# A decoder layer in float32: order of loads, weight splits and row normalisation in the first projection stage

## The chip, the cores and the metric

The kernel runs on one core of one Trainium2 chip. The metric is the device time of one execution in microseconds (us); lower is better. The core has a matrix engine (PE, with its weight loads listed apart as PEld), a vector engine (DVE), a scalar engine (ACT), a general engine (POOL), and a queue engine (SP) that issues all DMA transfers of the stage discussed here.

## The reference, cut to what matters

`x` has 4 sequences of 512 tokens with 1024 channels each, all float32. The layer adds self-attention, cross-attention over a context, and a routed feed-forward block:

```python
x = x + attn(layernorm(x), wq, wk, wv, wo)        # causal, rotary embedding on q and k
x = x + cross_attn(layernorm(x), ctx, ctx, mask)
x = x + ffn(layernorm(x), ...)
```

The change touches only the first step of the first line: `layernorm(x)` (mean and variance over 1024 channels, epsilon 1e-5, no gain) and the three products with `wq`, `wk` and `wv`.

## The kernel before, in words

The program is a chain of stages a to e written by hand: for each engine there is one list of instructions in a fixed order, and semaphores order the engines among each other. Stage a (`stage_a`) normalises `x` and makes q, k and v; b is the self-attention, c and d the cross-attention, e the feed-forward part. Each stage takes over where the one before ends.

**How stage a is tiled.** The 2048 tokens are 16 tiles of 128 rows, in two halves of `HT` = 8 tiles. The weights are 6 column blocks of 512; a half runs through all 6, so there are 12 steps `J` of 8 slots `t`, 96 slots in all (`SLOTS`). Steps 0 and 1 give v and steps 2 to 5 q and k, which are rotated (`KINDS` below 4); in the second half steps 6 to 9 give q and k, and 10 and 11 give v. One slot is one output tile in PSUM: 8 chunks of the contraction times 3 products, since each operand is split into a high and a low part (`XH`, `XL`, `WH`, `WL`) and high*high, low*high and high*low are added. That makes 24 matmuls of 512 columns a slot.

**What prepares a token tile** `u`: SP loads it (`load_x`, L230, into one of two buffers); DVE takes the moments (L369 to L372), POOL the power -1/2 (L297), DVE subtracts and scales (L377, into `xn`); PE transposes the 8 blocks into the PSUM tile `Tx`, of which there is one (`rows_t`, L439); ACT rounds the high part out of it (`xhi`, L325) and DVE subtracts for the low part (`xlo`, L381). `rows_t(u)` waits for `xn` of tile `u` and for `xlo` of tile `u - 1`, which frees `Tx`.

**What prepares a weight block** `J`: SP loads it in four parts of 512 KB (`load_w`, L235) into a single buffer `wraw`; for each part ACT rounds the high part (L322) and DVE subtracts for the low part (L361). `WH` and `WL` are double-buffered by step. A part of the next block may be loaded when both splits of the same part are done.

**The order around the change.** `norm_in(J, t)` (L179) says in which slot a tile is normalised: tiles 2 to 7 in slots 0 to 5 of step 0, tiles 8 to 15 in the slots from (5, 3) to (6, 2). In the same slot, after the slot's matmuls, PE transposes that same tile. DVE's list for a slot is: the normalisation of that slot's tile, then the slot's result (the copy of a v tile, L428, or in odd slots of a q or k step the rotation of two tiles, L395 and L397), then `xlo`, then the low parts of two rotated tiles (`slo`, L404), then a weight split where one stands: block 1 in slot (0, 2), block `J + 2` at slot 7 of each step. A result tile of PSUM may be overwritten 4 slots later, and a v result is stored from one of two buffers (`vst`), so its copy waits for the store of two tiles earlier. SP's list interleaves token loads, weight loads and the stores of the slot three slots back, and a wait in it holds everything behind it.

Of the kernel before, what the change touches and what calls it, by code (L numbers as in the profile page):

```python
# [35 lines left out]
NT = TOK // P  # L36
# [99 lines left out]
def stage_a(nc, keep, block, feed, x, wqkvT, rope, ident_d, causal_d, qk_hi, qk_lo, v_dram):  # L136
# [4 lines left out]
    HT = NT // 2  # L141
# [5 lines left out]
    STEPS = 2 * NJ  # L147
    SLOTS = [(J, t) for J in range(STEPS) for t in range(HT)]
    KINDS = [4, 5, 0, 1, 2, 3] + [0, 1, 2, 3, 4, 5]
    HALF_AT = 3  # L150
    SCALE = (-1.0 / D ** 0.5, 1.0)
    FEED_AT = len(SLOTS) - HT
    k = Kit(nc, "a", LOW_AT)
# [25 lines left out]
    def norm_in(J, t):  # L179


        if J == 0 and t + 2 < HT:
            return t + 2
        if J == NJ - 1 and t >= HALF_AT:
            return HT + t - HALF_AT
        if J == NJ and t < HALF_AT:
            return NT - HALF_AT + t
        return None

    def half_stored(sp):  # L190
        for s in range(2):
# [36 lines left out]
    @block.sync  # L228
    def _(sp):
        def load_x(u):  # L230

            wait(sp, xn_ready, u - 1)
            sp.dma_start(xb[:, u % 2, :], x[u * P:(u + 1) * P, :]).then_inc(x_in[u % 2], 16)

        def load_w(J):  # L235
            for p in range(PARTS):

                wait(sp, whi_ready, (J - 1) * PARTS + p + 1)
                wait(sp, wlo_ready, (J - 1) * PARTS + p + 1)
                rows = slice(p * PC * P, (p + 1) * PC * P)  # L240
                sp.dma_start(wraw[:, p * PC:(p + 1) * PC, :],
                             wqkvT[rows, KINDS[J] * 512:(KINDS[J] + 1) * 512]
                             .rearrange("(c p) n -> p c n", p=P)).then_inc(w_in[p], 16)

        def store(J, t):
            h, j = J // NJ, KINDS[J]
            b = h * 2 + t // QT
            if j < NR:
                kq, part, r = j // 2, t % 2, rope_tile(J, t)

                row = (kq * B + b) * C + (j % 2) * 512 + t % QT // 2 * 2 * P
                for ready, buf, dst in ((shi_ready, st_hi, qk_hi), (slo_ready, st_lo, qk_lo)):
                    sp.wait_ge(ready, r + 1)
                    sp.dma_start(dst[row:row + 2 * P, :].rearrange("(p two) t -> two p t", two=2)[part],
                                 buf[:, r % 2, :].bitcast(F32)).then_inc(st_out[r % 2], 16)
            else:
                n = tiles_before(J, t, False)
                sp.wait_ge(v_ready, n + 1)

                row = (b * G + (j - NR) * 4) * S  # L260
                sp.dma_start(v_dram[row:row + 4 * S, :].rearrange("(g q p) c -> q p g c", q=QT, p=P)[t % QT],
                             vst[:, n % 2, :].rearrange("p (g c) -> p g c", g=4)).then_inc(v_out[n % 2], 16)

        load_x(0)
        sp.dma_start(ident[:, :], ident_d).then_inc(const_in, 16)
        load_x(1)
        load_w(0)
        for n, (J, t) in enumerate(SLOTS):
            u = norm_in(J, t)
            if u is not None and u < HT:  # L270
                load_x(u)

            if J == NJ - 1 and t == 1:
                load_x(HT)
                load_x(HT + 1)
            if u is not None and HT < u < NT - 1:
                load_x(u + 1)
            if n == 0:
                load_w(1)
                sp.dma_start(rope_sb[:, :, :], rope).then_inc(feed.tables_in, 16)  # L280
            if t == 5 and J + 2 < STEPS:
                load_w(J + 2)
            if n >= 3:
                store(*SLOTS[n - 3])
            if n == FEED_AT:
                half_stored(sp)
                sp.dma_start(feed.causal[:, :], causal_d).then_inc(feed.tables_in, 16)
                load_heads(sp, feed, 0, feed.Q0, feed.K0, qk_hi, qk_lo)
                load_values(sp, feed, 0, feed.V0, v_dram)
        for n in (-3, -2, -1):  # L290
            store(*SLOTS[n])
# [24 lines left out]
    def _(act):  # L316
# [16 lines left out]
        def shi(r):  # L333
# [2 lines left out]
            wait(act, st_out[r % 2], r // 2 * 32)  # L336
            nc.scalar.activation(st_hi[:, r % 2, :], qcos[:, r % 2, :], ACT.Copy).then_inc(shi_ready, 1)  # L337

        xhi(0)
        split_w(0, range(2))  # L340
        xhi(1)
        split_w(0, range(2, PARTS))
        for J, t in SLOTS:
            u = norm_in(J, t)
            if u is not None:
                xhi(u)
            for r in behind(J, t) or ():
                shi(r)
            if J == 0 and t == 2:
                split_w(1)  # L350
            if t == HT - 1 and J + 2 < STEPS:
                split_w(J + 2)

    @block.vector
    def _(dve):
# [7 lines left out]
                                        in1=WH[:, J % 2, p * PC:(p + 1) * PC, :].bitcast(F32),  # L363
                                        op=ALU.subtract).then_inc(wlo_ready, 1)

        def norm(u):
            s = u % 2
            dve.wait_ge(x_in[s], (u // 2 + 1) * 16)
            nc.vector.bn_stats(stats[:, 0, :], xb[:, s, 0:512])  # L369
            chain(nc.vector.bn_stats(stats[:, 1, :], xb[:, s, 512:1024]))  # L370
            chain(nc.vector.bn_aggr(mv[:, s, :], stats[:, :, :]))
            nc.vector.tensor_scalar(out=veps[:, s:s + 1], in0=mv[:, s, 1:2], scalar1=EPS, scalar2=None,  # L372
                                    op0=ALU.add).then_inc(var_ready, 1)
            dve.wait_ge(rstd_ready, u + 1)

            wait(dve, xt_ready, u - 1)
            nc.vector.tensor_scalar(out=xn[:, s, :], in0=xb[:, s, :], scalar1=mv[:, s, 0:1],  # L377
                                    scalar2=rstd[:, s:s + 1], op0=ALU.subtract,
                                    op1=ALU.mult).then_inc(xn_ready, 1)

        def xlo(u):  # L381
            dve.wait_ge(xhi_ready, u + 1)
# [22 lines left out]
                                    in1=st_hi[:, s, :].bitcast(F32), op=ALU.subtract).then_inc(slo_ready, 1)  # L405

        norm(0)
        norm(1)
        xlo(0)
        split_w(0, range(2))  # L410
        xlo(1)
        split_w(0, range(2, PARTS))
        for n, (J, t) in enumerate(SLOTS):
            if rope_tile(J, t) == 0:
                dve.wait_ge(feed.tables_in, 16)
            u = norm_in(J, t)
            if u is not None:
                norm(u)
            r = rope_tile(J, t)
            if r is not None:  # L420
                if r % 2:
                    rotate(J, n, r)
            else:
                dve.wait_ge(mm_done, n + 1)
                v = tiles_before(J, t, False)

                wait(dve, v_out[v % 2], v // 2 * 16)
                nc.vector.tensor_copy(vst[:, v % 2, :], M[:, n % 4, :]).then_inc(v_ready, 1)  # L428
            if u is not None:
                xlo(u)  # L430
            for r in behind(J, t) or ():
                slo(r)
            if J == 0 and t == 2:
                split_w(1)
            if t == HT - 1 and J + 2 < STEPS:
                split_w(J + 2)

    @block.tensor
    def _(pe):  # L439
# [35 lines left out]
        rows_t(1)  # L475
        for J, t in SLOTS:
            project(J, t)
            u = norm_in(J, t)
            if u is not None:
                rows_t(u)  # L480

# [1790 lines left out]
```

## Time and profile before

| what | us |
|---|---|
| time, median of 3 runs | 2977.94 |
| lowest and highest run | 2975.91, 2982.55 |
| the profiled execution, its time | 2973.83 |
| the same, its span in the trace | 2972.0 |
| PE busy | 2891.8 (97%) |
| DVE busy | 2296.5 (77%) |
| ACT busy | 2102.1 (71%) |
| mean granted TensorE clock | 0.994 of full |

The span is the time from the first to the last instruction of the profiled execution. Busy times are of instructions that compute; waiting and issuing are not in them. A timeline line gives start, duration, engine, line of the kernel and operation; a bracket at its end names how long the engine was idle before it and who ended that.

### The profile page before, as it was taken

How to read it: one execution, taken by the hardware profiler on the slowest of the kernel's cores; microseconds unless marked ns; L12 is line 12 of the kernel's file. 1: busy time of each engine (PE TensorE's matmuls, PEld its weight loads, DVE VectorE, ACT ScalarE, POOL GpSimd, SP SyncE). 2: the span in 40 equal slices, each digit the busy share in tenths (PEclk: the TensorE clock that was granted, in tenths of full speed). 3: DMA queues.
4: the chain of work that ended last, by engine and by line, in shares of the span. 5: the costliest groups of instructions: out<-in, count | busy, mean ns of one | idle time of the engine just before them, and what ended most of it. 6: DMA issues, size and time to landing. Idle time of an engine off the chain costs nothing.

```text
span 2972.0 us, 56100 instructions
## 1 busy us (share of the span) xinstructions
PE 2891.8 (97%) x19962; PEld 2163.4 (73%) x19962; DVE 2296.5 (77%) x5356; ACT 2102.1 (71%) x4002; POOL 707.7 (24%) x990
## 2 busy tenths in 40 slices
PE   7999999999999999999999999999999999999998
PEld 6888788766666787777777777777777777777765
DVE  5355644399989456888889888889888898888756
ACT  2122221299999223899998999998999999999875
POOL 0022221133221001223232322323232322323112
PEclk9999999999999999999999999999999999999999
DMA  5335343477776696213121222313131221212051
GB/s 174 117 124 180 129 149 120 114 189 192 183 184 153 201 289 179 48 37 73 37 67 42 50 60 69 72 37 73 37 72 37 59 50 41 68 37 62 30 147 76
DMA packets 264819, 301.62 MB, mean 101 GB/s; under 512 B 25376, under 2 KB 177120, under 8 KB 264288
## 3 DMA queue, kind: packets, MB, share of 16 engines
q1 hardware_dynamic: 264544, 298.04, 37.0%
q8 instruction: 162, 2.65, 0.4%
q14 instruction: 113, 0.93, 0.1%
HBM read 205.70 MB, written 92.27 MB: 100 GB/s over the span
## 4 chain that ended last, share of the span: by engine, by line
PE 90%; DVE 5%; issue 2%; DMA 1%; ACT 1%; SPq 0%; POOL 0%; DVEq 0%; POOLq 0%
PE d_T L1322 23%; PE a_M L469 16%; PE d_SC L1305 15%; PE ffn_O L1344 13%; PE c_M L1077 6%; PE b_T L708 3%; PE b_SC L699 3%; PE b_O L720 3%; PE e_U L1862 2%; PE d_T L1358 2%; DVE b_prob L814 1%; PE ffn_O L1348 1%; PE d_T L1330 1%; PE e_RA L1878 1%; PE c_T L1066 1%
## 5 line engine op out<-in xcount | busy, mean ns | idle before, releaser
L1322 PE MATMUL d_T<-feed_ident,d_prob 128*128 128x128 f32 x6144 | 845.1, 273 | 1.8 <-ACT d_PT L1426 0.8
L1415 ACT ACTIVATE d_prob<-d_prob,dsmall_nmax 128x1608 f32<-128x1608 f32 x512 | 838.3, 1637 | 0.6 <-DVE dsmall_nmax L1483 0.6
L1322 PEld LDWEIGHTS d_T<-feed_ident,d_prob 128*128 128x128 f32 x6144 | 732.6, 141 | 64.0 <-issue 11.8
L1426 ACT ACTIVATE d_PT<-d_T 128x512 f32<-128x512 f32 x1024 | 600.6, 598 | 157.4 <-PE d_T L1322 156.6
L1483 DVE CUSTOM_DVE_ANT_0 d_prob<-d_SC,cross_mask 128x804 f32<-128x804 f32 x512 | 508.3, 993 | 156.6 <-PE d_SC L1305 156.1
L1483 DVE CUSTOM_DVE_ANT_0 d_prob<-d_SC,cross_mask,dsmall_nmax 128x804 f32<-128x804 f32 x512 | 535.5, 1046 | 0.1
L1344 PE MATMUL ffn_O<-d_PT,near_V 128*32 128x512 f32 x3072 | 408.8, 605 | 0.0
L769 ACT ACTIVATE b_prob<-b_prob,b_nmax 128x128 f32<-128x128 f32 (+3 forms) x512 | 284.2, 561 | 101.3 <-DVE b_nmax L814 98.7
L1494 DVE COPY d_PT<-d_T 128x512 f32<-128x512 f32 x512 | 351.1, 686 | 4.3 <-PE d_T L1322 4.2
L1305 PE MATMUL d_SC<-cross_K,feed_Q 128*128 128x402 f32 x1024 | 320.4, 394 | 4.2 <-DVE dsmall_nmax L1483 3.8
L1305 PE MATMUL d_SC<-cross_K,qs_Q 128*128 128x402 f32 x1024 | 320.1, 394 | 0.0
L1254 POOL TENSOR_TENSOR dsmall_share<-dsmall_final,dsmall_rinv 128x4 f32<-128x4 f32 x128 | 25.9, 202 | 1150.0 <-DVE dsmall_part L1517 1150.0
L814 DVE CUSTOM_DVE_ANT_0 b_prob<-b_SC,feed_causal 128x128 f32<-128x128 f32 (+3 forms) x512 | 229.2, 481 | 26.8 <-PE b_SC L699 26.7
L1305 PEld LDWEIGHTS d_SC<-cross_K,feed_Q 128*128 128x128 f32 x1024 | 155.0, 191 | 122.1 <-issue 65.2
L1305 PEld LDWEIGHTS d_SC<-cross_K,qs_Q 128*128 128x128 f32 x1024 | 153.8, 190 | 120.0 <-issue 67.1
L708 PE MATMUL b_T<-feed_ident,b_prob 128*128 128x128 f32 x1280 | 219.3, 274 | 0.7 <-ACT b_prob L769 0.6
L469 PE MATMUL a_M<-a_XH,a_WH 128*128 128x512 f32 x512 | 200.6, 392 | 0.0
L469 PE MATMUL a_M<-a_XL,a_WH 128*128 128x512 f32 x512 | 199.8, 390 | 0.0
L469 PE MATMUL a_M<-a_XH,a_WL 128*128 128x512 f32 x512 | 199.6, 390 | 0.0
L337 ACT ACTIVATE a_st_hi<-a_qcos 128x512 fp32r<-128x512 f32 x64 | 39.9, 630 | 197.4 <-POOL a_qcos L312 197.4
L708 PEld LDWEIGHTS b_T<-feed_ident,b_prob 128*128 128x128 f32 x1280 | 163.2, 141 | 12.0 <-ACT b_prob L769 1.2
L312 POOL TENSOR_TENSOR a_qcos<-a_qcos,a_qsin 128x512 f32<-128x512 f32 x64 | 88.3, 1401 | 299.8 <-DVE a_qsin L397 299.8
(210 smaller groups left out, 4586.1 us busy)
## 6 DMA issues: line engine op xcount, KB each, us to landing
cross_kraw<-in_ctxT SPq DMA_DIRECT2D x128, 201.0 KB, 3.9
a_wraw<-in_wqkvT SPq DMA_DIRECT2D x48, 512.0 KB, 6.7
qk_hi<-a_st_hi SPq DMA_DIRECT2D x64, 256.0 KB, 2.3
qk_lo<-a_st_lo SPq DMA_DIRECT2D x64, 256.0 KB, 2.5
a_x<-in_x SPq DMA_DIRECT2D x16, 512.0 KB, 4.4
v_dram<-a_vst SPq DMA_DIRECT2D x32, 256.0 KB, 2.3
feed_K<-qk_hi SPq DMA_DIRECT2D x32, 256.0 KB, 7.2
feed_K<-qk_lo SPq DMA_DIRECT2D x32, 256.0 KB, 7.3
```

The costliest lines, as they stand in the source:

```text
L469: last = nc.tensor.matmul(M[:, n % 4, :], rows, cols, start=c == 0 and q == 0, stop=c == CC - 1 and q == 2)
L708: last = nc.tensor.transpose(T[:, T_BANK[n], c * P:(c + 1) * P], prob[:, n % RING, c * P:(c + 1) * P], ident[:, :])
L769: nc.scalar.activation(row, row, ACT.Exp, bias=nmax[:, s, n:n + 1], scale=-1.0, accum_out=rsum[:, s, n:n + 1]).then_inc(ex_done, 1)
L814: nc.vector.tensor_tensor_reduce(out=prob[:, n % RING, 0:cols], in0=SC[:, SC_BANK[n], 0:cols], in1=causal[:, S - cols:S], scale=1.0, scala ...
L1077: last = nc.tensor.matmul(M[:, 2 * s + half, :], a[s][:, c, :], w[:, half, c, :], start=c == 0 and q == 0, stop=c == CC - 1 and q == 2)
L1305: last = nc.tensor.matmul(SC[:, half, c, 0:KQ], Q[s][:, j, qt * P:(qt + 1) * P], K[:, s, begin + part_ * KQ:begin + (part_ + 1) * KQ], sta ...
L1322: last = nc.tensor.transpose(T[:, b, c * P:(c + 1) * P], prob[:, n % RING, at + (4 * g + c) * P:at + (4 * g + c + 1) * P], ident[:, :])
L1344: nc.tensor.matmul(O[tile, :], V[:, s, 4 * r + c, :], PT[:, qt % 2, 4 * r + c, :], start=r == 0, stop=False)
L1415: nc.scalar.activation(prob[:, n % RING, :], prob[:, n % RING, :], ACT.Exp, bias=nmax[:, s, 1, n:n + 1], scale=-1.0, accum_out=rsum[:, s, ...
L1426: nc.scalar.activation(PT[:, qt % 2, 4 * g:4 * g + 4, j * P:(j + 1) * P], T[:, slot_of(use), :].rearrange("p (c t) -> p c t", t=P), ACT.Co ...
L1483: nc.vector.tensor_tensor_reduce(out=prob[:, n % RING, cols].rearrange("p (c k) -> p c k", k=KQ), in0=SC[:, half, :, 0:KQ], in1=mask[:, qt ...
L1494: nc.vector.tensor_copy(PT[:, qt % 2, 4 * g:4 * g + 4, j * P:(j + 1) * P], T[:, slot_of(use), :].rearrange("p (c t) -> p c t", t=P)).then_ ...
```

## The change

In the first step the four parts of weight block 0 are loaded with token tiles 0, 1 and 2 between them, and DVE takes the splits of block 0 and the normalisations of tiles 1 and 2 in a new order (`norm` is cut into `moments` and `centre`). Weight block 1 is loaded one part per slot from slot (0, 2) on instead of whole at slot 0, and split in slots 5, 6 and 7 (one, two and one part) instead of whole in slot 2. Block 2 is loaded at slot (1, 0) and split in slot (1, 3). In the second half each tile is normalised one slot earlier, from slot (5, 2) on, while its transposes and `xhi`, `xlo` stay in the slot where they were (`rows_in`). The rotation table is loaded in slot (0, 7).

```diff
--- before.py
+++ after.py
@@ -147,7 +147,8 @@
     STEPS = 2 * NJ
     SLOTS = [(J, t) for J in range(STEPS) for t in range(HT)]
     KINDS = [4, 5, 0, 1, 2, 3] + [0, 1, 2, 3, 4, 5]
-    HALF_AT = 3
+    NORM_AT = 2
+    SECOND_AT = {5: range(0, 1), 6: range(1, 3), 7: range(3, 4)}
     SCALE = (-1.0 / D ** 0.5, 1.0)
     FEED_AT = len(SLOTS) - HT
     k = Kit(nc, "a", LOW_AT)
@@ -181,11 +182,15 @@
 
         if J == 0 and t + 2 < HT:
             return t + 2
-        if J == NJ - 1 and t >= HALF_AT:
-            return HT + t - HALF_AT
-        if J == NJ and t < HALF_AT:
-            return NT - HALF_AT + t
+        if J == NJ - 1 and t >= NORM_AT:
+            return HT + t - NORM_AT
+        if J == NJ and t < NORM_AT:
+            return NT - NORM_AT + t
         return None
+
+    def rows_in(J, t):
+
+        return norm_in(J, t) if J == 0 or J * HT + t == 0 else norm_in(*SLOTS[J * HT + t - 1])
 
     def half_stored(sp):
         for s in range(2):
@@ -232,8 +237,8 @@
             wait(sp, xn_ready, u - 1)
             sp.dma_start(xb[:, u % 2, :], x[u * P:(u + 1) * P, :]).then_inc(x_in[u % 2], 16)
 
-        def load_w(J):
-            for p in range(PARTS):
+        def load_w(J, parts=range(PARTS)):
+            for p in parts:
 
                 wait(sp, whi_ready, (J - 1) * PARTS + p + 1)
                 wait(sp, wlo_ready, (J - 1) * PARTS + p + 1)
@@ -263,25 +268,31 @@
 
         load_x(0)
         sp.dma_start(ident[:, :], ident_d).then_inc(const_in, 16)
+        load_w(0, range(1))
         load_x(1)
-        load_w(0)
+        load_w(0, range(1, 2))
+        load_x(2)
+        load_w(0, range(2, PARTS))
         for n, (J, t) in enumerate(SLOTS):
             u = norm_in(J, t)
-            if u is not None and u < HT:
+            if u is not None and 2 < u < HT:
                 load_x(u)
 
-            if J == NJ - 1 and t == 1:
+            if J == NJ - 1 and t == 0:
                 load_x(HT)
                 load_x(HT + 1)
             if u is not None and HT < u < NT - 1:
                 load_x(u + 1)
-            if n == 0:
-                load_w(1)
+            if J == 0 and 2 <= t < 2 + PARTS:
+                load_w(1, range(t - 2, t - 1))
+            if J == 0 and t == HT - 1:
                 sp.dma_start(rope_sb[:, :, :], rope).then_inc(feed.tables_in, 16)
-            if t == 5 and J + 2 < STEPS:
+            if J and t == 5 and J + 2 < STEPS:
                 load_w(J + 2)
             if n >= 3:
                 store(*SLOTS[n - 3])
+            if n == HT:
+                load_w(2)
             if n == FEED_AT:
                 half_stored(sp)
                 sp.dma_start(feed.causal[:, :], causal_d).then_inc(feed.tables_in, 16)
@@ -336,19 +347,22 @@
             wait(act, st_out[r % 2], r // 2 * 32)
             nc.scalar.activation(st_hi[:, r % 2, :], qcos[:, r % 2, :], ACT.Copy).then_inc(shi_ready, 1)
 
+        split_w(0, range(1))
         xhi(0)
-        split_w(0, range(2))
+        split_w(0, range(1, 2))
         xhi(1)
         split_w(0, range(2, PARTS))
         for J, t in SLOTS:
-            u = norm_in(J, t)
+            u = rows_in(J, t)
             if u is not None:
                 xhi(u)
             for r in behind(J, t) or ():
                 shi(r)
-            if J == 0 and t == 2:
-                split_w(1)
-            if t == HT - 1 and J + 2 < STEPS:
+            if J == 0 and t in SECOND_AT:
+                split_w(1, SECOND_AT[t])
+            if J == 1 and t == 3:
+                split_w(2)
+            if J and t == HT - 1 and J + 2 < STEPS:
                 split_w(J + 2)
 
     @block.vector
@@ -363,7 +377,7 @@
                                         in1=WH[:, J % 2, p * PC:(p + 1) * PC, :].bitcast(F32),
                                         op=ALU.subtract).then_inc(wlo_ready, 1)
 
-        def norm(u):
+        def moments(u):
             s = u % 2
             dve.wait_ge(x_in[s], (u // 2 + 1) * 16)
             nc.vector.bn_stats(stats[:, 0, :], xb[:, s, 0:512])
@@ -371,12 +385,19 @@
             chain(nc.vector.bn_aggr(mv[:, s, :], stats[:, :, :]))
             nc.vector.tensor_scalar(out=veps[:, s:s + 1], in0=mv[:, s, 1:2], scalar1=EPS, scalar2=None,
                                     op0=ALU.add).then_inc(var_ready, 1)
+
+        def centre(u):
+            s = u % 2
             dve.wait_ge(rstd_ready, u + 1)
 
             wait(dve, xt_ready, u - 1)
             nc.vector.tensor_scalar(out=xn[:, s, :], in0=xb[:, s, :], scalar1=mv[:, s, 0:1],
                                     scalar2=rstd[:, s:s + 1], op0=ALU.subtract,
                                     op1=ALU.mult).then_inc(xn_ready, 1)
+
+        def norm(u):
+            moments(u)
+            centre(u)
 
         def xlo(u):
             dve.wait_ge(xhi_ready, u + 1)
@@ -405,16 +426,21 @@
                                     in1=st_hi[:, s, :].bitcast(F32), op=ALU.subtract).then_inc(slo_ready, 1)
 
         norm(0)
-        norm(1)
+        split_w(0, range(1))
+        moments(1)
         xlo(0)
-        split_w(0, range(2))
+        centre(1)
+        split_w(0, range(1, 2))
+        moments(2)
+        split_w(0, range(2, 3))
+        centre(2)
+        split_w(0, range(3, PARTS))
         xlo(1)
-        split_w(0, range(2, PARTS))
         for n, (J, t) in enumerate(SLOTS):
             if rope_tile(J, t) == 0:
                 dve.wait_ge(feed.tables_in, 16)
             u = norm_in(J, t)
-            if u is not None:
+            if u is not None and u != 2:
                 norm(u)
             r = rope_tile(J, t)
             if r is not None:
@@ -426,13 +452,16 @@
 
                 wait(dve, v_out[v % 2], v // 2 * 16)
                 nc.vector.tensor_copy(vst[:, v % 2, :], M[:, n % 4, :]).then_inc(v_ready, 1)
+            u = rows_in(J, t)
             if u is not None:
                 xlo(u)
             for r in behind(J, t) or ():
                 slo(r)
-            if J == 0 and t == 2:
-                split_w(1)
-            if t == HT - 1 and J + 2 < STEPS:
+            if J == 0 and t in SECOND_AT:
+                split_w(1, SECOND_AT[t])
+            if J == 1 and t == 3:
+                split_w(2)
+            if J and t == HT - 1 and J + 2 < STEPS:
                 split_w(J + 2)
 
     @block.tensor
@@ -475,7 +504,7 @@
         rows_t(1)
         for J, t in SLOTS:
             project(J, t)
-            u = norm_in(J, t)
+            u = rows_in(J, t)
             if u is not None:
                 rows_t(u)
```

## Rows read from the trace of the kernel before

**Rows 1.** The page: the chain that ended last, shares of the span by engine.
```profile
PE 90%; DVE 5%; issue 2%; DMA 1%; ACT 1%; SPq 0%; POOL 0%; DVEq 0%; POOLq 0%
```

**Rows 2.** Waits of PE, 0 to 120 us: waiter, releaser, total us, times, longest.
```profile
PE a_Tx L445 <- DVE a_xn L377: 13.9, 5, 7.6
```

**Rows 3.** Timeline of PE, 0 to 66 us: transposes, and single matmuls.
```profile
12.06 1.94 PE L445 MATMUL a_Tx<-feed_ident,a_xn 128*128 128x128 f32 x8 [2.54 <-DVE a_XL L384]
...
13.65 0.78 PE L469 MATMUL a_M<-a_WH,a_XH 128*128 128x512 f32 x1
...
17.64 0.44 PE L469 MATMUL a_M<-a_WH,a_XH 128*128 128x512 f32 x1
...
21.74 1.10 PE L445 MATMUL a_Tx<-feed_ident,a_xn 128*128 128x128 f32 x8 [0.47 <-DVE a_xn L377]
...
29.16 1.09 PE L445 MATMUL a_Tx<-feed_ident,a_xn 128*128 128x128 f32 x8 [0.85 <-DVE a_xn L377]
...
35.74 1.09 PE L445 MATMUL a_Tx<-feed_ident,a_xn 128*128 128x128 f32 x8
...
46.85 1.97 PE L445 MATMUL a_Tx<-feed_ident,a_xn 128*128 128x128 f32 x8 [4.53 <-DVE a_xn L377]
...
55.64 1.03 PE L445 MATMUL a_Tx<-feed_ident,a_xn 128*128 128x128 f32 x8
...
61.75 0.39 PE L469 MATMUL a_M<-a_WL,a_XH 128*128 128x512 f32 x1
62.65 1.09 PE L445 MATMUL a_Tx<-feed_ident,a_xn 128*128 128x128 f32 x8 [0.52 <-DVE a_xn L377]
```

**Rows 4.** Timeline of DVE, 0 to 66 us.
```profile
31.35 1.22 DVE L384 TENSOR_TENSOR a_XL<-a_Tx,a_XH 128x1024 fp32r<-128x1024 f32 x1 [1.65 <-ACT a_XH L330]
32.50 0.68 DVE L369 BATCH_NORM_STATS2 a_stats<-a_x 128x6 f32<-128x512 f32 x1
...
34.87 0.81 DVE L377 TENSOR_SCALAR a_xn<-a_x,a_mv,a_rstd 128x1024 f32<-128x1024 f32 x1 [0.66 <-POOL a_rstd L297]
...
39.07 4.62 DVE L361 TENSOR_TENSOR a_WL<-a_wraw,a_WH 128x1024 fp32r<-128x1024 f32 x4
```

**Rows 5.** Windows: PE, PEld, DVE, ACT, POOL busy us, PEclk, DMA share, GB/s.
```profile
40.00:50.00 10.00, 5.47 (x23) 4.45 (x22) 6.75 (x11) 2.70 (x3) 0.55 (x1) 0.75 0.21 68
```

**Rows 6.** Chain of waits, 0 to 64: start, us, what.
```profile
1.62 5.92 DMA a_x<-in_x
...
49.34 7.82 DMA v_dram<-a_vst
```

**Rows 7.** DMAs issued 2.05 to 2.30 us; last, us to landing.
```profile
a_wraw<-in_wqkvT SPq DMA_DIRECT2D x1, 512.0 KB, 6.8
```

**Rows 8.** Timeline of SP, 0 to 110 us: the issue of x2.
```profile
7.45 0.34 SPq L233 DMA_DIRECT2D a_x<-in_x  x1
```

**Rows 9.** Timeline of ACT, 0 to 66 us.
```profile
14.04 1.02 ACT L330 ACTIVATE a_XH<-a_Tx 128x1024 fp32r<-128x1024 f32 x1 [1.57 <-PE a_Tx L445]
```

**Rows 10.** Waits of PE, 240 to 360 us.
```profile
PE a_Tx L445 <- DVE a_xn L377: 8.1, 5, 4.9
```

**Rows 11.** Timeline of PE, 255 to 340 us: four transposes.
```profile
270.36 1.03 PE L445 MATMUL a_Tx<-feed_ident,a_xn 128*128 128x128 f32 x8
...
299.57 1.09 PE L445 MATMUL a_Tx<-feed_ident,a_xn 128*128 128x128 f32 x8 [1.21 <-DVE a_xn L377]
...
311.01 1.75 PE L445 MATMUL a_Tx<-feed_ident,a_xn 128*128 128x128 f32 x8 [4.87 <-DVE a_xn L377]
...
326.09 1.09 PE L445 MATMUL a_Tx<-feed_ident,a_xn 128*128 128x128 f32 x8
```

**Rows 12.** Timeline of DVE, 255 to 345 us.
```profile
280.74 1.28 DVE L404 TENSOR_TENSOR a_st_lo<-a_qcos,a_st_hi 128x512 fp32r<-128x512 f32 x2
...
299.43 0.68 DVE L395 SCALAR_TENSOR_TENSOR a_qcos<-a_M,a_rope 128x512 f32<-128x512 f32 x1
...
302.96 4.89 DVE L361 TENSOR_TENSOR a_WL<-a_wraw,a_WH 128x1024 fp32r<-128x1024 f32 x4
```

## The prediction

> **What bounds the kernel now.** First the page's chain: nine tenths of the span end on PE, so a microsecond counts when PE stands still, or runs at its lower clock, for it [rows 1]. Then PE's waits over the stretch that the change touches. In the first 120 us PE waits 13.9 us in 5 waits for `xn`; the 7.6 of them before the first tile lie ahead of anything that the change reorders, which leaves 6.3 [rows 2]. In the second half's turnover, 240 to 360 us, it waits 8.1 us in 5 waits for the same `xn` [rows 10]. Between the two stretches PE's list of waits is empty. So there are two places, and both wait for DVE, which is late with a normalisation. PE's timeline shows where: before tile 5's transposes it is idle for 4.53 us and then starts slowly (8 transposes in 1.97 us against 1.09), with a granted clock of 0.75 from 40 to 50 us, a mean of stretches at 2.4 and at 1.2 GHz [rows 3, 5]. DVE's timeline names the cause: the four splits of weight block 1, 4.62 us, stand in front of that normalisation [rows 4]. In the second half the same thing happens at tile 13: 4.89 us of splits stand on DVE, PE is idle for 4.87, and its transposes then take 1.75 [rows 11, 12].
>
> **Units of work.** From the rows: a split of one part on DVE 1.15 (4.62 / 4); `xlo` 1.15 (31.35 to 32.50); a whole normalisation 3.2 (32.50 to 35.68, the end of the `xn` at 34.87), of which moments 1.7, POOL's power 0.66, `centre` 0.81 [rows 4]; a rotation pair 2.4 and two `slo` 1.2 [rows 12]; ACT about 1.0 for any operation of 1024 elements, and `xhi` starts 2.0 after the transposes (12.06 to 14.04) [rows 3, 9]. One slot of PE with transposes takes 6.34 when it waits for nothing: tile 6's transposes start at 55.64, the slot's last matmul at 61.75, and the next thing can start one matmul pitch of 0.23 later [rows 3].
>
> **Part 1, the start.** SP's list changes from x0, identity, x1, four weight parts, x2 to x0, identity, part 0, x1, part 1, x2, parts 2 and 3. x2 waits for `xn` of tile 0 and was issued at 7.45 [rows 8]; parts 2 and 3 now stand behind that wait, some 5 us later than before. x1 was the third in the queue and landed at 7.54 (1.62 + 5.92) [rows 6]; part 0 was the fourth, issued just after 2.05, and landed 6.8 later, at 8.9 [rows 7]. With their places exchanged part 0 lands at about 7.5 and x1 at 8.9. ACT then splits part 0 until 8.6 and DVE until 9.8; moments of tile 1 until 11.5, `xlo` of tile 0 until 12.65 (it hides the power), `centre` until 13.5. So the transposes of tile 1 start at 13.5 where they started at 12.06: a loss of 1.4, because a split now stands in front of the normalisation. After them: `xhi` of tile 1 at 15.5 to 16.5, parts 2 and 3 on ACT until 17.5 and 18.4 (for these they may land as late as 16; two places later than x2 they should by 14). DVE: part 1 until 14.6, moments of tile 2 until 16.3, part 2 from 17.5 to 18.7, `centre` 19.5, part 3 20.6, `xlo` of tile 1 21.8. PE: first matmul at 13.5 + 1.6 = 15.1. Before, 9 matmuls took 3.99 us (0.44 each) from 13.65 to 17.64, and then they ran at 0.23 [rows 3]. If the slow stretch keeps its length from tile 1's transposes (5.6 us), the first slot ends at 22.5; if it keeps its time of day (17.64), at 21.8. I take 22.2 for tile 2's transposes, against 21.74 before: a loss of 0.5. Bounds: 21.8, and 23.6 if part 0 lands only in the fourth place at 8.9.
>
> The Trainium skill ("DMA: Bandwidth & Descriptors", section "Queues, rings and completion order") says that an engine takes descriptors in ring order but that completion is not in the order of issue; the landings read above came in order, and if part 0 didn't the sum would be the later bound just given.
>
> **Part 2, slots 0 to 5 of step 0.** No split is left between normalisations 3 to 7, and x3 is requested right after `xn` of tile 1 (13.5) instead of behind a weight block, so the 0.85 before tile 3 goes too. What is late next is DVE's loop: `xlo` of a tile, the whole normalisation of the next, then its transposes. The trace has that loop undisturbed between tiles 3 and 4: 29.16 to 35.74, 6.58 us, 0.24 over PE's 6.34 [rows 3, 4]. Five of these after tile 2: 22.2 + 32.9 = 55.1 for tile 7's transposes, which started at 62.65 [rows 3]. **Gain 7.5** (4.53 idle, 0.85, 0.52, and the slow slot after tile 5, less the start); bounds 7.9 and 6.1.
>
> **Part 3, where the moved splits go.** The moved loads and splits have to hide elsewhere. Part 0 of block 1 is split after `xlo` of tile 7, parts 1 and 2 in slot 6, when no tile is left to prepare. Part 3 stands behind the copy of slot 7: it is ready some 0.7 + 1.15 = 1.9 us after that slot ends, and PE reaches it after 18 matmuls, 18 x 0.23 = 4.1 us. Cost nothing; without that cover it would be at most 1.9. Block 2 moves to slot (1, 3), five slots (27 us) before it is needed; nothing. On SP the request for block 2 now waits at slot (1, 0) for those last splits and holds the stores of slots (0, 6) and later for some 8 us; the copies that need these buffers come late by up to 5 us, and PE has four result tiles (22 us) before it notices. In step 0 SP's stores stand behind a token request that waits for `xn` and one weight part. The store of slot 0 goes out 0.8 after tile 3's transposes start; the copy of slot 2 wants its buffer 6.6 after them and may be 1.5 late (the 2.2 until `xlo` of tile 4, less its own 0.7), so the store has 7.3 us before DVE's loop is pushed. The nearest row is a store that took 7.82, behind a token tile and four weight parts [rows 6]. Behind one part I take zero; with 7.82 it costs 0.5 in three slots, 1.5.
>
> **Part 4, the second half.** The amount of work per slot stays, only the tile number moves up by one. Tiles 8 and 9 are ready when tile 8's transposes start at 270.36 [rows 11]: the two normalisations and two `slo` ahead of them take 7.6 us of the 8.5 that lie between two rotations (two slots of 24 x 0.227, less 2.4). From there PE would go on every 6.34. In two slots DVE needs two normalisations, two `xlo`, one rotation, two `slo`: 12.3 against PE's 12.7, so it keeps up until the split. In order: rotation and `xlo` 8 end at 274.2, normalisation 10 at 277.3, `xlo` 9 280.0, `slo` 281.2, normalisation 11 284.4, rotation 286.8, `xlo` 10 288.0, normalisation 12 291.1, `xlo` 11 292.7, `slo` 293.9, normalisation 13 297.1, rotation 299.5, `xlo` 12 300.7, split of block 7 305.5, normalisation 14 308.6, `xlo` 13 309.8, `slo` 310.9, normalisation 15 314.1, rotation 316.5, `xlo` 14 317.7. PE's transposes of tiles 9 to 13 start unhindered, the last at 302.1. Tile 14 wants 308.4 and has to wait for `xlo` 13 until 309.8; tile 15 wants 316.1 and waits for `xlo` 14 until 317.7. So the wait for `xn` goes, and a shorter one for `xlo` of 1.4 and 1.6 takes its place. Before, tile 15's transposes started at 326.09 [rows 11]: **gain 8.4**. Bounds: 11.4 if neither wait arises (7 x 6.34 from 270.36 gives 314.7), 7.4 if DVE comes out 1 us later. After a wait of 1.21 PE's transposes still ran in 1.09, so I add nothing for the clock [rows 11].
>
> **The sum.** 7.5 + 8.4 = 15.9. On the profiled execution (time 2973.83, span 2972.0) that gives 2957.9; the median of the runs shown is 2977.94, 4.1 above it, and the prediction is made against that: 2962.0. Everything after tile 15 is the same instructions released by PE, so I expect it to move as a whole.
>
> **Rivals.** (a) *The clock falls for short gaps*, the slower side. Step 0 would consist of slots with a gap of some 0.24 between them; if that is enough to drop the clock, all 192 matmuls of the step run at 0.44 instead of 0.23, 40 us more, net 3002. It decides as soon as PE stands still at every slot. Against it: the slots from 21.74 to 41 have just such gaps, up to 0.85, and PE keeps its pace; only after 4.53 and 4.87 did it fall [rows 3, 11]. Chance 0.03. The Trainium skill ("TensorE: Matmul & The Clock Gate", section "A second HAM failure mode: psum-queue depth-cycling") says that small idle times between groups of matmuls, when frequent, make the clock go to and fro; by that rule this rival would come about, and the trace does not agree with it for gaps of this size.
> (b) *Half of it only.* DVE's lists are the bound in both stretches: if stores push the loop (1.5), part 0 lands late (1.4) and the second half's splits and `slo` run 3 us longer beside POOL's work, 10 us are left: 2968. Chance 0.13; it lies in the range.
> (c) *The gain doesn't arrive*, the change not doing what it says: something not in these lists (block 1 or 2 late, a transfer at the start of stage b) eats two thirds or more, 2973 to 2980. For it: nothing in the rows; against it: PE's waits between the two places are nil and the transfers there have several slots in hand. Chance 0.09.
>
> **How the numbers follow.** Forecast (15.9 with its own bounds) 0.75, (b) 0.13, (c) 0.09, (a) 0.03. The bounds give gains of 7.9 + 11.4 = 19.3 down to 6.1 - 1.5 + 7.4 = 12.0, and (b) 10: 2958.6 to 2968. The runs before lie from 2.0 below to 4.6 above their median; with part of that, 2957 to 2970. A measurement of this kernel can tell about 0.2%, 6 us, from no change. Faster by more: forecast, (b) and little of (c), 0.88; within 0.2%: 0.08; slower: (a) and a bit, 0.04.
>
> **What would show it.** Right: PE's waits in the first 120 us keep the 7.6 and lose the rest; tile 2's transposes at about 22, tile 7's at 55, 6.6 apart; first-slot matmuls slow until 18 to 19. Second half: no wait for `xn`, two of about 1.5 for `xlo` near 308 and 316 less the shift of 7.5. Wrong: transposes of tile 1 later than 15, DVE waiting for a store in slots 2 to 4, PE waiting for `whi` or `wlo` at the start of step 1, or a loop of more than 6.6.

## The result, and the profile after

| | before | after |
|---|---|---|
| time, median, us | 2978.29 | 2960.98 |
| lowest to highest of 4 runs | 2975.91 to 2982.55 | 2959.91 to 2963.19 |
| span of the profiled execution | 2972.0 | 2961.4 |
| first matmul of stage b | 571.9 | 555.9 |

The ratio is 0.9943 with a 95% interval of 0.9931 to 0.9954: faster by 0.6%, 17.3 us, between 13.7 and 20.5. Forecast were 2962.0 and a gain of 15.9.

The chain that ended last still lies on PE, with two points more of it than in [rows 1], and DVE's part, 5% before, is down to 4%:

```profile
PE 92%; DVE 4%; issue 2%; DMA 1%; ACT 1%; SPq 0%; POOL 0%; DVEq 0%; POOLq 0%
```

PE's waits from 0 to 120 us and from 220 to 360 us (waiter, releaser, total, times, longest). Where [rows 2] had five waits for `xn` there are two, before tiles 0 and 1; where [rows 10] had 8.1 us for `xn` there are two short ones for `xlo`:

```profile
PE a_Tx L474 <- DVE a_xn L394: 11.7, 2, 7.7
...
PE a_Tx L474 <- DVE a_XL L405: 2.5, 2, 1.3
```

PE's timeline in step 0. The transposes of tiles 1 to 7 (the line of tile 6 is left out) answer to those in [rows 3]; between them stand the first matmul of the first slot and the one at which its pace rises:

```profile
13.66 1.97 PE L474 MATMUL a_Tx<-feed_ident,a_xn 128*128 128x128 f32 x8 [4.02 <-DVE a_xn L394]
15.28 0.78 PE L498 MATMUL a_M<-a_WH,a_XH 128*128 128x512 f32 x1
...
18.41 0.45 PE L498 MATMUL a_M<-a_WH,a_XL 128*128 128x512 f32 x1
...
22.38 1.03 PE L474 MATMUL a_Tx<-feed_ident,a_xn 128*128 128x128 f32 x8
...
28.89 1.09 PE L474 MATMUL a_Tx<-feed_ident,a_xn 128*128 128x128 f32 x8
...
35.45 1.09 PE L474 MATMUL a_Tx<-feed_ident,a_xn 128*128 128x128 f32 x8
...
42.02 1.09 PE L474 MATMUL a_Tx<-feed_ident,a_xn 128*128 128x128 f32 x8
...
55.16 1.09 PE L474 MATMUL a_Tx<-feed_ident,a_xn 128*128 128x128 f32 x8
```

After tile 2 nothing is 4.53 us late any more, the tiles come every 6.57 us (tile 3 6.51 after tile 2), and the window from 40 to 50 us, which had a granted clock of 0.75 [rows 5], has 1.00, the full 2.4 GHz (columns as there):

```profile
40.00:50.00 10.00, 9.99 (x52) 7.90 (x52) 6.21 (x12) 1.31 (x2) 1.10 (x2) 1.00 0.75 238
```

What the start pays is seen on ACT and DVE. ACT waits for part 0 of the weights until 7.81 and DVE for ACT, and only then DVE turns to tile 1 (first fence ACT, second DVE). The last line of the second is the copy of slot (1, 0), which waits 5.20 us for a store, without PE noticing:

```profile
7.81 1.06 ACT L333 ACTIVATE a_WH<-a_wraw 128x1024 fp32r<-128x1024 f32 x1 [5.81 <-DMA a_wraw<-in_wqkvT]
```
```profile
8.90 1.22 DVE L375 TENSOR_TENSOR a_WL<-a_wraw,a_WH 128x1024 fp32r<-128x1024 f32 x1 [1.34 <-ACT a_WH L333]
...
35.62 0.69 DVE L454 COPY a_vst<-a_M 128x512 f32<-128x512 f32 x1 [0.22 <-DMA v_dram<-a_vst]
...
74.24 0.69 DVE L454 COPY a_vst<-a_M 128x512 f32<-128x512 f32 x1 [5.20 <-DMA v_dram<-a_vst]
```

The second half, to be held against [rows 11, 12]. PE: tiles 8, 13, 14, 15. DVE: the splits of block 7, then `xlo` of tiles 13 and 14, for which PE waits:

```profile
262.87 1.03 PE L474 MATMUL a_Tx<-feed_ident,a_xn 128*128 128x128 f32 x8
...
294.60 1.03 PE L474 MATMUL a_Tx<-feed_ident,a_xn 128*128 128x128 f32 x8
...
302.29 1.06 PE L474 MATMUL a_Tx<-feed_ident,a_xn 128*128 128x128 f32 x8 [1.19 <-DVE a_XL L405]
...
310.13 1.06 PE L474 MATMUL a_Tx<-feed_ident,a_xn 128*128 128x128 f32 x8 [1.30 <-DVE a_XL L405]
```
```profile
293.01 4.90 DVE L375 TENSOR_TENSOR a_WL<-a_wraw,a_WH 128x1024 fp32r<-128x1024 f32 x4
...
300.93 1.22 DVE L405 TENSOR_TENSOR a_XL<-a_Tx,a_XH 128x1024 fp32r<-128x1024 f32 x1
...
308.76 1.22 DVE L405 TENSOR_TENSOR a_XL<-a_Tx,a_XH 128x1024 fp32r<-128x1024 f32 x1
```

So the 16.0 us that stage b starts earlier are 7.5 at tile 8 (270.36 to 262.87) and 8.5 between tiles 8 and 15 (55.73 before, 47.26 after).

**What doesn't fit yet**: the two spans differ by 10.6 only. The execution profiled before lies 4.5 us under the median of its kernel's runs, and the one profiled after is the slowest of its four, 2.2 above the median; so the two spans were an unlike pair. The first matmuls of stages b and c (the lines of a tile's instructions; "571.9 to 954.1" are first and last start) show where the rest went, kernel before first:

```profile
L699 PE MATMUL b_SC<-feed_K,feed_Q x256: 282/408/712, 571.9 to 954.1; 128*128 128x256 f32 x64, 128*128 128x384 f32 x64
...
L1077 PE MATMUL c_M<-out_WH,out_AH x128: 389/389/500, 973.5 to 1151.6; 128*128 128x512 f32 x128
```
```profile
L728 PE MATMUL b_SC<-feed_K,feed_Q x256: 282/419/794, 555.9 to 940.1; 128*128 128x256 f32 x64, 128*128 128x384 f32 x64
...
L1106 PE MATMUL c_M<-out_WH,out_AH x128: 389/389/499, 961.2 to 1139.3; 128*128 128x512 f32 x128
```

Stage b took 401.6 us before and 405.3 after. Windows of 20 us at the same two places of the program, before and then after, show PE's granted clock (the third number from the end) lower in the second:

```profile
832.00:852.00 20.00, 17.87 (x131) 12.65 (x131) 16.61 (x63) 17.15 (x61) 6.09 (x6) 0.91 0.96 224
972.00:992.00 20.00, 20.00 (x114) 16.02 (x107) 6.82 (x10) 2.87 (x4) 0.55 (x1) 1.00 0.50 156
```
```profile
816.00:836.00 20.00, 16.73 (x111) 12.68 (x111) 14.69 (x57) 15.31 (x55) 5.07 (x5) 0.83 1.02 224
956.00:976.00 20.00, 19.02 (x102) 13.63 (x101) 6.31 (x11) 2.75 (x4) 1.16 (x2) 0.91 0.48 153
```

A mean of 0.83 over 20 us is 6.8 us at 1.2 GHz, 0.91 is 3.6; at half the pace they cost 3.4 and 1.8, against 1.8 and nothing before: by this estimate 3.4 of the 3.7 us. In the other windows of the stage the two traces have the same clock. Whether the change brings this or the single execution is the first experiment.

### The profile page after: what moved, and what is told of

It is laid out like the page before. It is cut to its first block, busy times and chain, and to the rows that moved or that the text cites. A ratio compares the mean times of both kernels' runs of the same rounds, so it can differ in the third digit from the quotient of the medians.

```text
span 2961.4 us, 56100 instructions
## 1 busy us (share of the span) xinstructions
PE 2888.9 (98%) x19962; PEld 2160.6 (73%) x19962; DVE 2296.4 (78%) x5356; ACT 2102.5 (71%) x4002; POOL 707.7 (24%) x990
## 4 chain that ended last, share of the span: by engine, by line
PE 92%; DVE 4%; issue 2%; DMA 1%; ACT 1%; SPq 0%; POOL 0%; DVEq 0%; POOLq 0%
PE d_T L1351 23%; PE a_M L498 17%; PE d_SC L1334 15%; PE ffn_O L1373 13%; PE c_M L1106 6%; PE b_T L737 3%; PE b_SC L728 3%; PE b_O L749 3%; PE e_U L1891 2%; PE d_T L1387 2%; DVE b_prob L843 1%; PE ffn_O L1377 1%; PE d_T L1359 1%; DVE d_prob L1512 1%; PE e_RA L1907 1%
```

## The experiments

Theory: there are two separate places where DVE held PE up, each worth what PE waited and lost of its clock there. Rivals: the gain is shared or given back behind stage a; the earlier token loads carry it, not the moved splits; short gaps would cost the clock.

**The changed kernel once more** (no edit).

> The changed kernel itself once more. Theory (the stretches behind stage a are the same work, and their length differs from execution to execution by PE's granted clock, not by the change): stage b starts at 555.9 us within 0.5 as in the first trace, while the stretch from there to stage c, 405.3 us there and 401.6 in the kernel before, may come out anywhere from 401 to 407, with granted clocks below 1 at the same few places; time 2961. Rival (the change lengthens stage b): again 405 or more.

Measured: 2961.24 us (ratio 0.9947, 0.9933 to 0.9960), span 2957.2.

```profile
L728 PE MATMUL b_SC<-feed_K,feed_Q x256: 282/390/507, 556.1 to 938.3; 128*128 128x256 f32 x64, 128*128 128x384 f32 x64
...
L1106 PE MATMUL c_M<-out_WH,out_AH x128: 388/389/502, 957.7 to 1135.8; 128*128 128x512 f32 x128
```

Stage b is back at 401.6, the span is 14.8 below that of before, the windows from 816 to 836 and from 956 to 976 have a clock of 1.00, and the first one, from 556 to 576, has 0.83, where both traces above have 0.91. In these three traces the clock falls at the same few places; how far, and whether at all, differs. The change doesn't lengthen stage b. Over the ten traces of this study that stretch came out between 401.5 and 407.0 whatever the kernel; one trace says a span to about 5 us, and the start of stage b is the better mark for a change in stage a.

**The first half alone.**

```diff
-    NORM_AT = 2
+    NORM_AT = 3
     def rows_in(J, t):
-        return norm_in(J, t) if J == 0 or J * HT + t == 0 else norm_in(*SLOTS[J * HT + t - 1])
+        return norm_in(J, t)
...
-            if J == NJ - 1 and t == 0:
+            if J == NJ - 1 and t == 1:
                 load_x(HT)
```

> Only the first half of the change: step 0 and blocks 0 to 2 as in the changed kernel, the second half's tiles normalised in their own slots as before. Theory (two separate places, each worth what PE waited there): tile 7's transposes start at about 55.2 us as in the changed kernel (62.65 before), stage b starts 7.5 us earlier than before, and the time is 2978.3 - 7.5 = 2971. Rival (what is won early is given back at the second half's turnover or in stage b, as 5 us of the 16 were in the one trace of the changed kernel): stage b starts less than 5 us earlier, or it starts 7.5 earlier and the time is 2975 or more.

Measured: 2969.73 us, 8.8 less than the kernel before (ratio 0.9971, 0.9960 to 0.9983). Tile 7's transposes start at 55.09. Stage b starts at 565.3, 6.6 earlier, of which the theory had 7.5: at tile 8 the lead was still 7.6 (262.78 against 270.36), and then the old wait before tile 13 was followed by a longer slow stretch. PE's timeline:

```profile
303.43 1.97 PE L474 MATMUL a_Tx<-feed_ident,a_xn 128*128 128x128 f32 x8 [4.84 <-DVE a_xn L394]
...
309.03 0.39 PE L498 MATMUL a_M<-a_XH,a_WH 128*128 128x512 f32 x1
```

5.6 us until matmuls run at the full pace; in the kernel before it took some 3.7 after the same wait [rows 11; the matmul at which the pace rises there starts at 314.69]. Nothing else of the lead was given back.

**The second half alone**, on the kernel before; ACT's `xhi` and DVE's `xlo` follow `rows_in` as PE's transposes do in the diff, and the loads of tiles 8 and 9 go one slot ahead with them.

```diff
-    HALF_AT = 3
+    HALF_AT = 2
+    def rows_in(J, t):
+        return norm_in(J, t) if J == 0 or J * HT + t == 0 else norm_in(*SLOTS[J * HT + t - 1])
...
             project(J, t)
-            u = norm_in(J, t)
+            u = rows_in(J, t)
             if u is not None:
                 rows_t(u)
```

> Only the second half of the change, on the kernel before: tiles 8 to 15 normalised one slot ahead, their transposes where they were. Theory: PE's 8.1 us of waits for xn between 240 and 360 us go, two waits of about 1.3 for xlo come, stage b starts 8.5 us earlier than before, and the time is 2978.3 - 8.5 = 2970. With the other half the gains add up to 16. Rival (the two halves share their gain): the time is 2965 or 2975 or more, and the two gains don't add up to that of the whole change.

Measured: 2970.60 us, 8.0 less than before (ratio 0.9975, 0.9965 to 0.9986); stage b starts at 564.0, 7.9 earlier. PE's waits from 220 to 370 us:

```profile
PE a_Tx L450 <- DVE a_XL L388: 2.6, 2, 1.3
```

The same two waits as in the whole change. 8.8 + 8.0 = 16.8 against 17.3 for both: the halves add up, and the rival of a shared gain falls. By the start of stage b it is 6.6 + 7.9 = 14.5 of 16.0: 0.9 of the rest is the longer slow stretch in the first half alone, and 0.5 is tile 7, whose transposes start at 63.17 in this trace (62.65 before).

**Block 1 split in slot 2 again**, and for that requested whole in slot 1; all else as changed.

```diff
-    SECOND_AT = {5: range(0, 1), 6: range(1, 3), 7: range(3, 4)}
+    SECOND_AT = {2: range(PARTS)}
...
-            if J == 0 and 2 <= t < 2 + PARTS:
-                load_w(1, range(t - 2, t - 1))
+            if J == 0 and t == 1:
+                load_w(1)
```

> The changed kernel with one thing undone: weight block 1 is requested whole in slot 1 and split whole in slot 2, as before. Theory (it is the four splits on DVE in front of tile 5's normalisation that cost PE, not the order of the loads): PE waits 4.5 us before tile 5's transposes and then runs at the lower clock for 4 to 5 us, tile 7's transposes start at 62, and the time is that of the changed kernel + 6.7 = 2968. Rival (the earlier token loads carry the gain): tile 7's transposes start within 2 us of 55.2, and the time stays at 2961 to 2963.

Measured: 2967.14 us, 6.2 above the changed kernel's 2960.98 (ratio to before 0.9956, 0.9941 to 0.9972, where that of the change was 0.9943). These two intervals overlap, so the trace is the firmer witness: stage b starts at 562.5, 6.6 later than with the change. PE's transposes of tiles 4 to 7, then the splits on DVE:

```profile
34.87 1.09 PE L474 MATMUL a_Tx<-feed_ident,a_xn 128*128 128x128 f32 x8
...
45.98 1.97 PE L474 MATMUL a_Tx<-feed_ident,a_xn 128*128 128x128 f32 x8 [4.53 <-DVE a_xn L394]
...
55.26 1.03 PE L474 MATMUL a_Tx<-feed_ident,a_xn 128*128 128x128 f32 x8
...
61.77 1.09 PE L474 MATMUL a_Tx<-feed_ident,a_xn 128*128 128x128 f32 x8
```
```profile
38.20 4.62 DVE L375 TENSOR_TENSOR a_WL<-a_wraw,a_WH 128x1024 fp32r<-128x1024 f32 x4
```

The idle time of [rows 3] is back to the hundredth, with the slow start behind it, and tile 7 is 6.6 us later than with the change. DVE waits for nothing before the splits and goes from them straight to tile 5's normalisation, so the later request for block 1 costs nothing here. The early token loads are still there, so the rival that they carry the gain falls: it is the four splits in front of tile 5.

**Growing gaps in step 0.**

```diff
-        def norm(u):
+        def norm(u, more=0):
             moments(u)
+            for _ in range(more):
+                chain(nc.vector.tensor_tensor(out=qsin[:, :, :].rearrange("p a b -> p (a b)"),
+                      in0=xb[:, u % 2, :], in1=xb[:, u % 2, :], op=ALU.subtract))
             centre(u)
...
-                norm(u)
+                norm(u, t if J == 0 else 0)
```

> The changed kernel with dead work added on DVE in step 0: between moments and centre of tiles 3, 4, 5, 6 and 7 stand 1, 2, 3, 4 and 5 subtractions of 1024 elements (1.2 us each) into a tile that is not in use then. Theory (short gaps leave PE's clock alone): PE waits of about 1.4, 2.6, 3.8, 5 and 6.2 us before these tiles; after the first two the transposes take 1.1 us and matmuls start every 0.23 us as without a gap, after the last two the transposes take 1.8 to 2.0 and matmuls start every 0.43 for some us. Rival (any frequent gap drops the clock): matmuls at 0.43 already behind tiles 3 and 4.

Measured: 2978.76 us in the one run. PE's transposes of tiles 3 to 6 and two matmuls after the last, then the window that holds these:

```profile
29.82 1.09 PE L477 MATMUL a_Tx<-feed_ident,a_xn 128*128 128x128 f32 x8 [0.99 <-DVE a_xn L394]
...
38.15 1.09 PE L477 MATMUL a_Tx<-feed_ident,a_xn 128*128 128x128 f32 x8 [1.75 <-DVE a_xn L394]
...
47.74 1.97 PE L477 MATMUL a_Tx<-feed_ident,a_xn 128*128 128x128 f32 x8 [3.03 <-DVE a_xn L394]
...
59.47 1.09 PE L477 MATMUL a_Tx<-feed_ident,a_xn 128*128 128x128 f32 x8 [3.84 <-DVE a_xn L394]
...
60.92 0.63 PE L501 MATMUL a_M<-a_WL,a_XH 128*128 128x512 f32 x1
...
61.35 0.63 PE L501 MATMUL a_M<-a_WH,a_XH 128*128 128x512 f32 x1
```
```profile
60.00:70.00 10.00, 7.62 (x30) 5.85 (x27) 8.15 (x11) 1.02 (x1) 1.46 (x1) 0.83 0.08 26
```

The gaps were smaller than expected: the added operations also cover POOL's power, and behind tiles 5 and 6 PE's slower slot fills part of the next gap. Behind 0.99 and 1.75 us the pace stays; behind 3.03 and 3.84 it falls to one matmul in 0.43, behind the second only 1.4 us after PE had started again; tile 7, behind 3.96, has slow transposes too (1.97). The change's gaps are about 0.24 in step 0 and 1.2 to 1.3 in the second half, no longer than those behind which the pace stayed: the slower rival falls. There is one gap of each size in one execution, and none between 1.75 and 3.03, so nothing is shown for that range.

**The split of block 7 later.**

```diff
-            if J == 1 and t == 3:
-                split_w(2)
-            if J and t == HT - 1 and J + 2 < STEPS:
+            if J in (1, NJ) and t == 3:
+                split_w(J + 1)
+            if J and J != NJ - 1 and t == HT - 1 and J + 2 < STEPS:
                 split_w(J + 2)
```

> The changed kernel with the split of block 7 moved from slot (5, 7) to slot (6, 3), five slots before the block is used. Theory (that split stands in front of tiles 14 and 15 and causes the two waits for xlo): PE's waits of 1.19 and 1.30 us near 302 and 310 go, tile 15's transposes start 2.5 us earlier (at 307.6), time 2961 - 2.5 = 2958.5. Rival (DVE has no time left in these slots anyway): waits of 1 us or more stay.

Measured: 2958.04 us, 3.2 less than the changed kernel in the same session (ratio to before 0.9932, 0.9920 to 0.9945). Stage b starts at 553.1, 2.8 earlier. PE has no wait from 220 to 370 us. Its transposes of tiles 8 and 15:

```profile
262.95 1.04 PE L474 MATMUL a_Tx<-feed_ident,a_xn 128*128 128x128 f32 x8
...
307.36 1.03 PE L474 MATMUL a_Tx<-feed_ident,a_xn 128*128 128x128 f32 x8
```

44.41 us, 7 times 6.34, where the change needed 47.26. What the change left behind in the second half was that split in front of tiles 14 and 15.

**Tile 1 ahead of part 0.**

```diff
         load_x(0)
         sp.dma_start(ident[:, :], ident_d).then_inc(const_in, 16)
-        load_w(0, range(1))
         load_x(1)
-        load_w(0, range(1, 2))
+        load_w(0, range(2))
         load_x(2)
...
         norm(0)
-        split_w(0, range(1))
-        moments(1)
+        norm(1)
         xlo(0)
-        centre(1)
-        split_w(0, range(1, 2))
+        split_w(0, range(2))
```

The last lines are DVE's list; ACT's splits of block 0 follow the same order.

> The changed kernel with the start's order of before for tile 1: its load and its normalisation ahead of part 0 of block 0, while tile 2's load stays ahead of parts 2 and 3 and its normalisation between the splits. Theory (the split of part 0 in front of tile 1's normalisation costs the start): tile 1's transposes start at 12.1 us instead of 13.66, tile 2's at 21.1 to 21.5 instead of 22.38, everything behind 0.9 to 1.3 earlier, time 2960. Rival (PE's slow first matmuls set the start, so tile 1's transposes earlier only make more of them slow): tile 2's transposes at 22 or later.

Measured: 2960.56 us (ratio to before 0.9942, 0.9930 to 0.9955), which can't be told from the changed kernel's 2961.24; but stage b starts at 554.2, 1.7 to 1.9 before the two traces of the changed kernel. PE's transposes of tiles 1 and 2:

```profile
12.04 1.94 PE L470 MATMUL a_Tx<-feed_ident,a_xn 128*128 128x128 f32 x8 [2.46 <-DVE a_XL L403]
...
20.70 1.03 PE L470 MATMUL a_Tx<-feed_ident,a_xn 128*128 128x128 f32 x8
```

1.7 earlier than 22.38, more than expected. The next experiment has the same start and has 20.83 there, although PE's pace rises 1.7 us later in it, so this is not the clock of one execution. The theory holds in the traces: the split in front of tile 1 was the price of the change's start.

**Both, and step 0 one slot ahead as well** (the edits shown above are left out; POOL takes tile 2's power ahead of the loop).

```diff
-        if J == 0 and t + 2 < HT:
-            return t + 2
+        if J == 0 and t + 3 < HT:
+            return t + 3
...
     def rows_in(J, t):
-        return norm_in(J, t) if J == 0 or J * HT + t == 0 else norm_in(*SLOTS[J * HT + t - 1])
+        if J == 0:
+            return t + 2 if t + 2 < HT else None
+        return norm_in(*SLOTS[J * HT + t - 1])
```

> Both of the two edits (tile 1 first; block 7 split in slot (6, 3)), and in step 0 each tile normalised one slot ahead of its transposes, as in the second half. Theory (DVE's loop of 6.57 us a slot is what bounds step 0; PE alone takes 6.34): the transposes of tiles 2 to 7 start 6.34 apart, 1.2 us in all, and with 1.1 and 2.5 from the other two the time is 2961 - 4.8 = 2956. Rival (loads or stores are next): the slots stay at 6.5 or more.

Measured: 2954.09 us, ratio to before 0.9922 (0.9909 to 0.9934): 7.2 below the changed kernel in the same session, and below either of the two edits alone. PE's transposes of tiles 2, 3 and 7, and its list of waits up to 120 us, to which nothing is added until stage b:

```profile
20.83 1.03 PE L473 MATMUL a_Tx<-feed_ident,a_xn 128*128 128x128 f32 x8
27.18 1.03 PE L473 MATMUL a_Tx<-feed_ident,a_xn 128*128 128x128 f32 x8
...
52.57 1.03 PE L473 MATMUL a_Tx<-feed_ident,a_xn 128*128 128x128 f32 x8
```
```profile
PE a_Tx L473 <- DVE a_xn L395: 7.6, 1, 7.6
PE a_Tx L473 <- DVE a_XL L406: 2.5, 1, 2.5
```

The slots are 6.35 long, so DVE's loop did bound step 0. Stage b starts at 550.3, 5.6 to 5.8 before the two traces of the changed kernel; the trace accounts for that much, and the 7.2 of the medians agree with it within the runs' spread. All that PE still waits for in stage a lies before the matmuls of the first slot.

## Why the prediction was right, point by point

**The bound** [rows 1, 2, 10]: right. Both halves alone gave their part, and the one split moved back took 6.2 us away again (6.6 at the start of stage b).

**Part 1, the start**: exchanging two places in the queue exchanged their landings. Part 0 was there at 7.8 (forecast 7.5) and x1 at 9.1 (8.9), tile 1's transposes started at 13.66 (13.5), PE's pace rose at 18.4, inside the two cases weighed (17.6 and 19.1), tile 2's transposes came at 22.38 (22.2). The loss was 0.64 for 0.5. That 22.2 came so near is in part luck. The sum let PE's pace alone end the first slot. In the repetition the pace rose 1.0 us earlier (17.37), and yet tile 2's transposes started at 22.58, since PE had to wait for the last low split of block 0:

```profile
21.13 0.47 PE L498 MATMUL a_M<-a_WH,a_XH 128*128 128x512 f32 x1 [0.23 <-DVE a_WL L375]
```

In the first trace PE came to that place at 21.02 without a wait, so both limits lay close together there. The prediction had this split done at 20.6; with the six matmuls behind it that alone gives 22.0, so its lower bound of 21.8 was out of reach.

**Part 2**: a loop of 6.57 (6.58), tile 7 at 55.16 (55.1), gain 7.5 as forecast. That DVE and not PE sets this pace was shown by taking the loop apart in the last experiment.

**Part 3**: PE waited for no weight part of blocks 1 and 2 and for no result tile. The stores were the closest call: DVE's copies waited 0.22 and 0.16 us for them in slots 2 and 4, inside the 1.5 that they had to spare, and 5.2 in slot (1, 0), where "up to 5" was worked out.

**Part 4**: 1.19 and 1.30 of waiting for `xlo` where 1.4 and 1.6 were worked out, 47.26 us from tile 8 to 15 for 47.3, gain 8.5 for 8.4.

**The sum**: 16.0 at the start of stage b for 15.9 (15.8 in the repetition), and 17.3 (13.7 to 20.5) by the medians. One step did not hold between the two profiled executions: "everything after tile 15 is the same instructions released by PE, so I expect it to move as a whole". It gave 2957.9 for the profiled execution, and that of the changed kernel took 2963.2. Of the 5.4 us (16.0 less 10.6), 3.7 went in stage b, where the repetition shows that the execution and not the change made the difference; the clock rows account for most of it. The other 1.7 went in stage e, from the first matmul into `e_U` to the end: 149.1 us before, 150.8 after. The 20 us in which that stage begins, before and then after, show the granted clock here too:

```profile
2820.80:2840.80 20.00, 16.38 (x60) 10.55 (x59) 7.01 (x25) 13.96 (x25) 1.02 (x1) 0.83 1.03 243
```
```profile
2808.40:2828.40 20.00, 16.31 (x52) 10.51 (x52) 6.69 (x24) 13.35 (x22) 1.02 (x1) 0.74 1.04 237
```

0.83 is 6.8 us at 1.2 GHz and 0.74 is 10.4; half the difference is 1.8 by the same estimate, which covers the 1.7. In the ten traces the stage took 148.4 us with 1.00 there, 149.1 to 149.9 with 0.83, and 150.8 to 151.3 with 0.74. Both traces of the changed kernel have 0.74, but the kernel with growing gaps, which holds the whole change, has 0.83, so the change alone does not settle it.

**What would show it**: one sign of being wrong did come, DVE waiting for a store in slots 2 to 4 (0.22 and 0.16 us); it cost nothing, as the loop stayed at 6.57, and the sign was drawn tighter than Part 3, which let the stores have 1.5. And one line was worded against the prediction's own steps. It let the first 120 us keep only the 7.6 us wait, but a start of tile 1 at 13.5 means that PE waits for its `xn`; that wait is 4.0 us and stands in the list, in place of the 2.5 for `xlo` before [rows 3].

**Rivals**: (a) fell with the growing gaps, and with step 0 itself, which keeps its pace with a gap in every slot. The Trainium skill ("TensorE: Matmul & The Clock Gate", section "A second HAM failure mode: psum-queue depth-cycling") says that small idle times, when frequent, make the clock go to and fro; that doesn't show here for gaps up to 1.75 us. (c) fell with the marks at stage b; of (b) nothing came but the 0.1 at the start.

## What to carry to other kernels

A split, a copy or any other block of work that has a later deadline should not stand in an in-order list ahead of the short operation that the busy engine waits for next; ask for each item of the list which slot first needs it, and put it behind all that is needed sooner. When one such wait is taken away, walk the same list on: here it named the two waits that would be left, within 0.3 us, and the next edit with them. Judge a change in an early stage by when the next stage starts, since the later stages move by several us from one execution to the next.

## What the runs showed of the hardware

The time from PE's restart until the full pace differs between executions of the same order of work: after the wait before tile 13 the clock was up within some 3.7 us in the kernel before and took 5.6 in the first half alone; in the start of the changed kernel matmuls were slow for 3.1 us in one trace (15.28 to 18.41) and for 1.85 in the other (15.52 to 17.37). This slow start does not show in the clock column: the window from 14 to 17 us of the changed kernel has 1.00 there, while matmuls start 0.43 apart, as they do at 0.50 in the kernel before from 48 to 50 us. So at the start the pace has to be read from the matmuls. And the fall need not come at the gap: behind the 3.84 us gap the first 8 transposes and two matmuls still ran at 2.4 GHz.
